# Routing operations in PSUM banks of their own, experts' biases loaded during the attention's tail, output products ahead of the logits

### Which function is being tuned?

```python
x = x + xattn(layernorm(x), ctx)          # x: 8 x 512 x 256; causal self attention and cross attention, 16 heads of 16
xf = layernorm(x).reshape(-1, 256)        # 4096 tokens
logits = xf @ gate_w + gate_b             # 64 experts
top_l, top_i = top_k(logits, 3)
gates = softmax(top_l)
# each expert takes the first 128 tokens that chose it, in token order
pos = (cumsum(one_hot(top_i.reshape(-1), 64)) * one_hot).sum(-1) - 1
h = gelu(buf @ w1[e] + b1[e])             # 256 -> 1024
y = h @ w2[e] + b2[e]                     # 1024 -> 256
x = x + sum over the 3 choices of gate * y (where pos < 128)
```

### Which lines change?

For tiles whose routing falls after the last scores, logits and places go to the two banks that held scores by query, and normal rows to the first bank of the scores by key. GpSimd's negation of the largest logit moves to VectorE; the calls of `dve.drain()` change with it. `largest` moves behind the maxima of k = 10. The first output product of unit s-2 is issued ahead of the logits, not behind them, in every step. GpSimd's scatter is split, with the deviation between its second and third part in the steps that have no unit at s-2. The experts' biases are loaded, and b1 transposed and copied, in steps TOTAL+1 to TOTAL+3 of `attend`; `qk`, whose space takes b2, now lives through the whole kernel.

```diff
@@ -114,11 +114,15 @@
         ident = whole.enter_context(nc.sbuf_tensor("ident", [P, P], F32))
         identb = whole.enter_context(nc.sbuf_tensor("identb", [P, P], BF16))
         w_in = [whole.enter_context(nc.semaphore(f"w_in{r}")) for r in range(U)]
+        b1_in, b2_in = (whole.enter_context(nc.semaphore(n)) for n in ("b1_in", "b2_in"))
+        qk = whole.enter_context(nc.sbuf_tensor("qk", [P, U, 3, G, S], BF16))
+        b1_rows = whole.enter_context(nc.sbuf_tensor("b1_rows", [P, E * FC // P, P], F32))
+        b1T = whole.enter_context(nc.sbuf_tensor("b1T", [P, E * FC], F32))
+        b2p = qk[0:PARTS].rearrange("p u w g n -> p (u w g n)")[:, 0:E * C]
         with ExitStack() as first:
             def sb(name, shape, dt):
                 return first.enter_context(nc.sbuf_tensor(name, shape, dt))
 
-            qk = sb("qk", [P, U, 3, G, S], BF16)
             cks = sb("cks", [P, 2, H, SC], BF16)
             vs = sb("vs", [P, U, NT, 2, D, G], F32)
             cvs = sb("cvs", [P, 2, 2, U, 2, D, 2], F32)
...
@@ -682,6 +686,16 @@
             sem(n) for n in ("lg_psum", "top", "neg", "hot", "exp", "place_psum", "place_read", "row"))
         blk = st.enter_context(nc.Block())
 
+        def logits_bank(r):
+
+            return R_BANK if r.s + LAG + 1 <= TOTAL + 1 else A_BANK
+
+        def places_bank(r):
+            return R_BANK if r.s + LAG + 2 <= TOTAL + 1 else A_BANK + 1
+
+        def normal_bank(r):
+            return T_BANK if r.s + LAG + 1 <= TOTAL + 3 else B_BANK
+
         def block(j):
             return pt[:, G * OFF[j]:G * OFF[j] + G * WID[j]].rearrange("p (h n) -> p h n", h=G)
 
...
@@ -733,6 +747,11 @@
                     load_x(a.back(LAG - 1))
                 if a.back(LAG + 2).exists:
                     store(a.back(LAG + 2))
+                if a.s == TOTAL + 1:
+                    sp.dma_start(b1_rows[:], b1.rearrange("e (c p) -> (e c) p", p=P).rearrange("(g q) p -> q g p", q=P)).then_inc(b1_in, 16)
+                if a.s == TOTAL + 3:
+                    sp.wait_ge(b_psum, NB * TOTAL)
+                    sp.dma_start(b2p, bias_d[:, 0:E].rearrange("i e c -> i (e c)")).then_inc(b2_in, 16)
                 if 0 <= a.s - TOTAL < U:
                     load_expert(sp, w1, w2, w1_sb, w2_sb, w_in, a.s - TOTAL, a.s - TOTAL)
 
...
@@ -783,32 +802,29 @@
                 wait(pool, xn_ready, r.s - 2)
                 pool.tensor_tensor(rstd[:, r.u % 2:r.u % 2 + 1], base[:, r.u % 2:r.u % 2 + 1], power[:], ALU.pow).then_inc(rstd_ready, 1)
 
-            def negate(r):
-                pool.wait_ge(top_ready, r.s)
-                wait(pool, exp_ready, r.s - 2)
-                pool.tensor_scalar(neg_top[:, r.u % 2:r.u % 2 + 1], top[:, r.u % 2, 0:1], -1.0, None, ALU.mult).then_inc(neg_ready, 1)
-
-
-            def scatter(r):
-                wait_apart(pool, row_ready, r.s, passed)
-                for k in range(TOPK):
-                    pool.indirect_dma_start(out=tab_d, out_offset=bass.IndirectOffsetOnAxis(ap=slot[:, r.u, k:k + 1], axis=0),
-                                            in_=row[:, r.s - 1, k, :], in_offset=None, bounds_check=CAP * E - 1,
-                                            oob_is_err=False).then_inc(table_out[r.u], 16)
+            def scatter(r, k):
+                if k == 0:
+                    wait_apart(pool, row_ready, r.s, passed)
+                pool.indirect_dma_start(out=tab_d, out_offset=bass.IndirectOffsetOnAxis(ap=slot[:, r.u, k:k + 1], axis=0),
+                                        in_=row[:, r.s - 1, k, :], in_offset=None, bounds_check=CAP * E - 1,
+                                        oob_is_err=False).then_inc(table_out[r.u], 16)
 
             def step(a):
                 m, b, o = a.back(1), a.back(2), a.back(3)
                 r = [a.back(LAG + k) for k in range(DEPTH)]
-                if r[2].exists:
-                    negate(r[2])
                 if m.exists:
                     split_maxima(m)
-                if r[1].exists:
+                if r[1].exists and a.back(3).exists:
                     deviation(r[1])
                 if b.exists:
                     mask(b, 0)
                 if r[2].exists:
-                    scatter(r[2])
+                    scatter(r[2], 0)
+                    scatter(r[2], 1)
+                if r[0].exists and not b.exists:
+                    deviation(r[0])
+                if r[2].exists:
+                    scatter(r[2], 2)
                 if b.exists:
                     mask(b, 1)
                 if o.exists:
...
@@ -950,27 +966,36 @@
                 pe.wait_ge(xn_ready, r.s)
 
                 wait(pe, mT_ready, min(m.s, TOTAL))
-                wait(pe, yT_ready, min(r.s + 1, TOTAL))
+                if normal_bank(r) == T_BANK:
+                    wait(pe, yT_ready, min(r.s + 1, TOTAL))
+                else:
+                    pe.wait_ge(b_exp, NB * TOTAL)
                 wait(pe, xnT_ready, r.s - 1)
                 for c in range(KC):
-                    mm = pe.transpose(ps[:, T_BANK, c * P:(c + 1) * P], xn[:, r.u % 2, c * P:(c + 1) * P], ident[:])
+                    mm = pe.transpose(ps[:, normal_bank(r), c * P:(c + 1) * P], xn[:, r.u % 2, c * P:(c + 1) * P], ident[:])
                 mm.then_inc(xnT_psum, 1)
 
             def gate_logits(r):
                 pe.wait_ge(xnT_ready, r.s)
 
-                wait(pe, x1_ready, min(r.s + 1, TOTAL))
-                wait(pe, place_read, r.s - 1)
-                pe.matmul(ps[:, R_BANK, 0:E], one[:], gb_sb[:], start=True, stop=False)
+                if logits_bank(r) == R_BANK:
+                    wait(pe, x1_ready, min(r.s + 1, TOTAL))
+                    wait(pe, place_read, r.s - 1)
+                else:
+                    pe.wait_ge(a_max, NA * TOTAL)
+                    wait(pe, top_ready, r.s - 1)
+                pe.matmul(ps[:, logits_bank(r), 0:E], one[:], gb_sb[:], start=True, stop=False)
                 for c in range(KC):
-                    mm = pe.matmul(ps[:, R_BANK, 0:E], xnT[:, r.u % 2, c, :], gw_sb[:, c, :], start=False, stop=(c == KC - 1))
+                    mm = pe.matmul(ps[:, logits_bank(r), 0:E], xnT[:, r.u % 2, c, :], gw_sb[:, c, :], start=False, stop=(c == KC - 1))
                 mm.then_inc(lg_psum, 1)
 
             def places(r):
                 pe.wait_ge(hot_ready, r.s)
                 wait(pe, place_read, r.s - 1)
-                pe.matmul(ps[:, R_BANK, 0:E], before[:], chosen[:, r.u, :], start=True, stop=False)
-                pe.matmul(ps[:, R_BANK, 0:E], ones[:], sofar[:, r.u, :], start=False, stop=True).then_inc(place_psum, 1)
+                if places_bank(r) != R_BANK:
+                    pe.wait_ge(a_max, NA * TOTAL)
+                pe.matmul(ps[:, places_bank(r), 0:E], before[:], chosen[:, r.u, :], start=True, stop=False)
+                pe.matmul(ps[:, places_bank(r), 0:E], ones[:], sofar[:, r.u, :], start=False, stop=True).then_inc(place_psum, 1)
 
             def step(a):
                 m, b, o = a.back(1), a.back(2), a.back(3)
...
@@ -984,6 +1009,8 @@
                         outputs(o, 2)
                     if k == 1 and o.exists:
                         outputs(o, 3)
+                    if k == 1 and a.s == TOTAL + 3:
+                        biases_by_unit()
                     if k == 1 and r[0].exists:
                         y_by_channel(r[0], m)
                     if k == 1 and r[2].exists:
...
@@ -998,12 +1025,20 @@
                         outputs_by_token(o)
                     if k == 7 and r[1].exists:
                         normal_by_channel(r[1], m)
+                    if k == 9 and b.exists:
+                        outputs(b, 0)
                     if k == 9 and r[1].exists:
                         gate_logits(r[1])
-                    if k == 9 and b.exists:
-                        outputs(b, 0)
                     if k == 11 and b.exists:
                         outputs(b, 1)
+
+            def biases_by_unit():
+
+                pe.wait_ge(b1_in, 16)
+                pe.wait_ge(b_exp, NB * TOTAL)
+                for g in range(E * FC // P):
+                    mm = pe.transpose(ps[:, B_BANK + 1, g * P:(g + 1) * P], b1_rows[:, g, :], ident[:])
+                mm.then_inc(b1_psum, 1)
 
             pe.wait_ge(route_in, 16 * 4)
             pe.wait_ge(consts, 1)
...
@@ -1056,7 +1091,7 @@
                 act.wait_ge(xnT_psum, r.s)
 
                 wait(act, lg_psum, r.s - 2)
-                act.copy(xnT[:, r.u % 2].rearrange("p c n -> p (c n)"), ps[:, T_BANK, 0:C]).then_inc(xnT_ready, 1)
+                act.copy(xnT[:, r.u % 2].rearrange("p c n -> p (c n)"), ps[:, normal_bank(r), 0:C]).then_inc(xnT_ready, 1)
 
             def gates(r):
                 act.wait_ge(neg_ready, r.s)
...
@@ -1075,6 +1110,9 @@
                         gates(r[2])
                     if k == 2 and r[0].exists:
                         copy_y(r[0])
+                    if k == 4 and a.s == TOTAL + 3:
```

(57 more changed lines are left out.)

### What does the profiler show before the change?

The page is one execution under the profiler, slowest core; times in us unless marked ns, Lnnn a source line. Parts: engine busy times, 40 slices in busy tenths (PEclk is TensorE's granted clock), DMA queues, the critical chain, the costliest instruction groups (busy, mean ns, idle before and its releaser), DMA issues. The chain is left out here.

```text
span 1163.7 us, 25357 instructions
## 1 busy us (share of the span) xinstructions
PE 1047.4 (90%) x8340; PEld 780.9 (67%) x8340; DVE 763.3 (66%) x1796; ACT 733.7 (63%) x1500; POOL 567.1 (49%) x675
## 2 busy tenths in 40 slices
PE   4888779899999999999999629999999999999996
PEld 3677534445454445555554419999999999999996
DVE  4777466668777887777774526666666666656663
ACT  3776506556666656666667218777777777777773
POOL 2677512335555555555555543456555454435442
PEclk9999959999999999999999559999999999999999
DMA  5689957788878887888867115999999999999992
GB/s 173 185 260 223 287 137 100 102 110 113 130 110 127 116 123 117 125 116 120 116 142 268 60 42 174 338 334 337 334 335 332 332 332 329 335 319 336 330 336 57
DMA packets 212639, 241.30 MB, mean 207 GB/s; under 512 B 53006, under 2 KB 187613, under 8 KB 212547
## 3 DMA queue, kind: packets, MB, share of 16 engines
q1 hardware_dynamic: 195810, 222.05, 74.5%
q0 software_dynamic: 15552, 17.30, 7.9%
q10 hardware_dynamic: 1188, 0.85, 0.2%
HBM read 197.70 MB, written 41.68 MB: 206 GB/s over the span
## 5 line engine op out<-in xcount | busy, mean ns | idle before, releaser
L1032 ACT ACTIVATE pt<-ps 128x512 f32<-128x512 f32 (+1 forms) x352 | 194.3, 566 | 178.6 <-PE ps L896 177.2
L1307 POOL DMA_INDIRECT out_rows<-yg,tab x64 | 145.4, 2271 | 221.6 <-DMA out_rows<-yg,tab 194.8
L1341 PE MATMUL ps<-xgT,w_sb 128*128 128x128 f32 x2048 | 240.9, 276 | 0.0
L1341 PEld LDWEIGHTS ps<-xgT,w_sb 128*128 128x128 f32 x2048 | 235.3, 193 | 0.2
L1098 DVE CUSTOM_DVE_ANT_0 masked_scores<-ps,tri 128x384 bf16<-128x384 f32 (+1 forms) x256 | 153.5, 620 | 58.3 <-PE ps L851 57.7
L1425 DVE TENSOR_TENSOR w_lo<-w_sb,w_hi 128x2048 fp32r<-128x2048 f32 x64 | 146.7, 2292 | 60.0 <-ACT w_hi L1390 60.0
L1390 ACT CAST w_hi<-w_sb 128x2048 fp32r<-128x2048 f32 x64 | 121.5, 1898 | 88.1 <-PE ps L1358 87.9
L851 PE MATMUL ps<-qk 96*128 96x384 bf16 (+3 forms) x512 | 144.4, 315 | 22.7 <-DVE negm L1098 10.1
L768 POOL TENSOR_SCALAR_AFFINE_SELECT pt<-pt 128x512 f32<-128x512 f32 x128 | 82.9, 648 | 154.0 <-ACT pt L1032 153.9
L1395 ACT ACTIVATE hT<-ps,b1T 128x128 f32<-128x128 f32 x512 | 146.4, 369 | 11.7 <-PE ps L1341 6.6
L1356 PE MATMUL ps<-w_hi,h_hi 128*128 128x256 f32 x512 | 151.3, 296 | 0.0
(11 more groups left out here) (157 smaller groups left out, 1789.6 us busy)
## 6 DMA issues: line engine op xcount, KB each, us to landing
w_sb<-in_L_ffn_w SPq DMA_DIRECT2D x128, 1024.0 KB, 7.7
qk_parts<-parts SPq DMA_DIRECT2D x96, 192.0 KB, 4.3
qk<-qk_parts SPq DMA_DIRECT2D x32, 576.0 KB, 6.3
qk<-qk_parts SPq DMA_DIRECT2D x96, 128.0 KB, 6.9
qk<-qk_parts SPq DMA_DIRECT2D x96, 64.0 KB, 7.2
x_sb<-in_x SPq DMA_DIRECT2D x8, 512.0 KB, 5.2
v_rows<-va SPq DMA_DIRECT2D x8, 512.0 KB, 4.6
vs<-v_rows SPq DMA_DIRECT2D x32, 128.0 KB, 8.0
```

The costliest lines, as they stand in the source:

```text
L1032: act.activation(dst, src, ACT.Exp).then_inc(b_exp, 1)
L1307: pool.indirect_dma_start(out=out, out_offset=bass.IndirectOffsetOnAxis(ap=tab[:, a.s - 1, 0:1].bitcast(U32), axis=0), in_=yg[:, a.u], in_ ...
L1341: mm = pe.matmul(ps[:, 2 + 2 * (a.u % 2) + n // 4, (n % 4) * P:(n % 4 + 1) * P], w1_sb[:, a.u, c, n * P:(n + 1) * P], xgT[:, a.u % 2, c, : ...
```

### What were the times without the change?

| | us |
|---|---|
| median of 3 runs | 1172.28 |
| lowest, highest | 1166.16, 1172.53 |
| profiled execution, its own time | 1165.46 |
| span in the profile | 1163.7 |
| PE busy in 560 to 580 us | 18.91 of 20 |
| DVE busy in 560 to 580 us | 16.32 of 20 |
| PE busy in 660 to 670 us, at a granted clock of 0.50 | 6.96 of 10 |
| PE busy in 680 to 690 us | 0 of 10 |

### What was predicted before the run?

While scores run, TensorE and VectorE were taken to bound the kernel in turn. The sum 1172.3 + 8 - 1.2 + 1.3 - 1.8 came near 1179 us, taken as 1177 for possible absorption of delay; range 1165 to 1185.

### What happened to the run time?

The changed kernel takes 1176.63 us in the median against 1172.53 us of the kernel before, measured beside it. The profiled execution after took 1182.01 us, with a span of 1180.2 us.

A forecast was written before the change was run, and what follows sets the result against it.

The forecast's parts named there:

- VectorE's longer end: At 24 steps' ends, one more operation and two more drains on VectorE cost 0.3 to 0.43 us per step.
- TensorE would lose it at its wait for the maxima: After a step's end, TensorE stands 0.35 us waiting for VectorE's maxima; what lengthens VectorE's stretch there lengthens the step.
- The output product ahead of the logits: In steps, it seems to fill TensorE's 0.37 us wait, but waits for the division reading the old banks: nothing counted.
- Banks of their own: In the tail, logits still follow the projection and wait for the normal rows' copy, so separate banks release nothing.
- The negation ahead of GpSimd's queue: In the last step, negation no longer queues behind three scatters: about 1.2 us gained.
- The early deviation: In the tail, it holds back the third scatter and the sum of outputs once: about 1.3 us lost.
- The early loads of the biases: At the experts' start, the biases' transfer no longer gates TensorE; the first layer starts about 1.8 us earlier.

### Why the prediction of a small loss was right

The kernel became 0.71% slower (1.0071 of before, 1.0040 to 1.0101) because VectorE got more to do between its last score maximum of a step and the first of the next: two more drains and the negation. A step is one of the 32 of `attend`, from its first cross score by query to that of the next. With that end of the step put back as it was, and the rest as changed, the kernel took 1165.03 us, 1.0011 of before, with the mean step back from 15.46 to 15.06 us; that part alone, put into the kernel before, gave 1.0098 and a step of 15.47 us. By the stretches of the profile, nothing else in the change moves the time by more than 2 us.

- **VectorE's longer end costs 0.3 to 0.43 us in each of 24 steps, 7 to 10 us in all.** Right in cause and size. Two more drains and the negation moved the comparison of the chosen experts from 0.53 to 0.95 us after the aggregate, and a regular step grew from 15.03 to 15.38 us. So 0.35 of the 0.42 us reached it: the two engines hand over to each other inside every step, VectorE waiting 0.65 us for TensorE's last scores at its end (0.51 after), and TensorE waiting for VectorE later in the next. VectorE is busy for only about 80% of the stretch (16.32 of 20 us), but its idle time hid only 0.07 us. One part was not foreseen: over 23 steps the loss is 9.1 us, not 23 x 0.35 = 8.1, because more of the steps are about 0.3 us longer than the regular one, with VectorE standing still for no cause that the profile names. The Trainium skill, page "VectorE: DVE Perf Modes", section "Rules for kernel authors", advises to minimise the count of operations on VectorE. The kernel with one operation more in each step is the slower one, which agrees, but taking out one of the drains, with the same operations, shortened the regular step too, by 0.19 us.
- **TensorE would lose it at its wait for the maxima.** This step missed. That wait hardly moved (8.2 us in the stretch from 250 to 600 us before, 7.4 after). A new one arose earlier in the step, for the sum of chosen experts that the places need: 5.7 us in 22 times. VectorE's later work delays everything behind it in its queue, and the first result that TensorE needs from that queue is the one that stops it.
- **The output product ahead of the logits gives nothing.** Right. It seemed to fill 0.37 us of idle TensorE in each step, but it has a wait of its own, for the division that reads the old outputs, and that one ended at the same time. After, TensorE waits 0.47 us before the output product; with the order put back alone it waits 0.38 us before the logits, and the step is the same within 0.01 us.
- **Banks of their own release nothing in the tail.** Right. The tail is the stretch from the last step's first cross score by query to the last slots. With the old banks put back alone it took 72.66 us, against 72.64. Before the change the logits already waited for the copy of the normal rows (0.47 us), which lies behind the projection in the same queue.
- **The negation ahead of GpSimd's queue gains 1.2 us in the last step.** Right by the traces, though no run changed it alone: from the last largest logits to the last slots it is 4.41 us before (676.35 to 680.76) and 3.28 us after (690.21 to 693.49).
- **The early deviation costs 1.3 us once.** The sign was right, the term too small: 1.9 us. Putting it back alone shortened the tail from 72.6 to 70.7 us. The deviation stands between the second and third scatter and waits there for VectorE's variance, 1.08 us idle, so that not only its own 0.57 us are added to what follows.
- **The early loads of the biases gain 1.8 us at the experts' start.** Nearly: 1.6 us, 17.6 to 16.0. The first product now waits for the gathered rows, which the table's own chain sets (scatter, read back, gather), and that is not touched. The gain stands in the stretches of the profile only: the whole times, with intervals of some 2 us to either side, do not resolve it.

The terms as forecast add up to +6.3 us. The stretches as measured give 9.1 (steps) + 0.5 (tail) - 1.6 (experts' start) = +8.0 us, and 0.71% of 1172 us is 8.3, with an interval from 4.7 to 11.8. In the tail, +1.9 for the deviation and -1.1 for the negation leave -0.3 that was not taken apart. The forecast of 1177 us lies 0.4 us from the median of 1176.63, and that is in part luck: it took the loss as 4.7 us, allowing for some of VectorE's delay to be absorbed, where the kernels measured against each other are some 8 us apart. Only 0.07 us of each step's 0.42 was absorbed, and the longer steps put 1.0 us back.

### What carries over to other kernels?

In a pipeline where two engines wait for each other in every step, an operation of 0.15 us with its drains can cost most of its time in every step (here 0.35 of 0.42 us), though its engine looks idle for a fifth of it: look for the chain of hand-overs, not for the busy share. Before moving work ahead to fill a wait, read what the moved work itself waits for. And before giving a buffer of its own to something, check that its rows wait for the buffer at all, and not for the data.

### What did the runs show of the hardware that was not expected?

- An explicit drain on VectorE between two operations of 0.15 us on one value per partition sets their starts 0.25 us apart, where they start 0.07 us apart without one. Taking one away from 24 steps shortened the regular one by 0.19 us (15.38 to 15.19), close to the 0.18 us that the starts show. On the pipeline flush after each operation, the Trainium skill, page "VectorE: DVE Perf Modes", section "The DRAIN you can't avoid", says that an operation that isn't held starts earlier; the starts 0.07 us apart of operations of 0.15 us agree with that.
- Two of the eight profiled executions took 453.3 and 454.2 us from the first to the last product with `w1`, and the other six 446.7 to 448.6. Both have waits of TensorE for gathered rows late in the stage, 5.6 us in four times and 3.9 in three, up to 2.0 us each; four other kernels with the same experts stage had none of them there. One is the changed kernel's, the other that of the kernel with one drain less, and these two executions took 5.4 and 6.3 us more than the medians of their kernels. That speaks for waits that come with the execution and not with the kernel; what brings them on stays open. They are 4.7 us of the 16.5 by which the two profiled spans (1163.7 and 1180.2 us) differ; another 3.1 lie ahead of the ninth step.
- The longer steps are no noise. In the changed kernel and in the four others with the same end of the step in full, the same five steps of 23 are 0.31 to 0.37 us over the regular one, and in the two with the old end one other step is, by 0.26 or 0.27. Each of them has a stop of VectorE that the profile names no cause for. So it goes with the program and not with the execution; the cause stays open.
